# A mixture-of-experts stage in fp32r pairs: the low parts of the expert weights made behind the token lists, in expert order, with a wait for each slot

### What does this kernel compute?

```python
def _moe(x, gate, w1, w2, w3):          # x: (8, 256, 256), E = 4 experts, HIDDEN = 768
    xf = x.reshape(-1, D)
    probs = jax.nn.softmax(xf @ gate, axis=-1)
    w, idx = jax.lax.top_k(probs, 2)
    w = w / jnp.sum(w, axis=-1, keepdims=True)
    comb = jnp.einsum('nk,nke->ne', w, jax.nn.one_hot(idx, 4))
    out = jnp.zeros_like(xf)
    for e in range(4):
        h = jax.nn.silu(xf @ w1[e]) * (xf @ w3[e])
        out = out + comb[:, e:e + 1] * (h @ w2[e])
    return out.reshape(B, S, D)
```

### What does the change do?

The twelve pieces are listed by expert (both up pieces, then the down piece). VectorE gets six of them, numbers 0, 1, 2, 3, 6 and 9: all of expert 0 and the first up piece of the other three. GpSimd gets the other six: the second up piece and the down piece of experts 1, 2 and 3. Neither makes any before `slots_ready`. VectorE makes two after it, ahead of `x_low(0)`, two behind `x_low(0)`, and one at the end of each of the first two slots' work. GpSimd makes two behind the first three gathers, two in its slot 0 (between a gather and a scatter) and two in its slot 1. TensorE's waits for all low pieces go; instead, slots 0 to 3 wait ahead of UA and ahead of `down` for the pieces of experts up to their own number. For that to hold each expert must have at least one slot, so the count of each is raised to at least 1 in the same instruction that added 127.

```diff
-        PIECES = [(0, e, k) for e in range(NE) for k in range(KD)] + [(1, e, 0) for e in range(NE)]
-        BY_VECTOR = (1, 4, 6, 9, 11)
+        PIECES = [x for e in range(NE) for x in ((0, e, 0), (0, e, 1), (1, e, 0))]
+        BY_VECTOR = (0, 1, 2, 3, 6, 9)
         BY_POOL = [i for i in range(len(PIECES)) if i not in BY_VECTOR]
+        FIRST_LOWS = 4
+
+        def lows(e, part):
+
+            last = 3 * e + (1, 2)[part]
+            return sum(i <= last for i in BY_VECTOR), sum(i <= last for i in BY_POOL)
...
         @block.gpsimd
         def _(pool):
-            for n, i in enumerate(BY_POOL):
+            def low_piece(j):
+                i = BY_POOL[j]
                 pool.wait_ge(s["weights_high"], i + 1)
...
             for n in range(3):
                 gather(n)
+            low_piece(0)
+            low_piece(1)
             for n in range(SLOTS):
                 if n + 3 < SLOTS:
                     gather(n + 3)
+                for j in range(2 * n + 2, min(2 * n + 4, len(BY_POOL))):
+                    low_piece(j)
                 pool.wait_ge(s["rows_scaled"], n + 1)
...
+            def weights_ready(n, part):
+
+                by_vector, by_pool = lows(min(n, NE - 1), part)
+                if by_vector:
+                    pe.wait_ge(s["weights_low_by_vector"], by_vector)
+                if by_pool:
+                    pe.wait_ge(s["weights_low_by_pool"], by_pool)
+
             def up(n, e, bank, c0, ready):
+                if n < NE and c0 == 0:
+                    weights_ready(n, 0)
...
             def down(n, e):
                 if n >= 2:
                     pe.wait_ge(s["rows_scaled"], n - 1)
+                if n < NE:
+                    weights_ready(n, 1)
...
             pe.wait_ge(s["slots_ready"], 1)
-            pe.wait_ge(s["weights_low_by_pool"], len(BY_POOL))
-            pe.wait_ge(s["weights_low_by_vector"], len(BY_VECTOR))
             turn_x(0)
...
-            ch.link(dve.tensor_scalar(tiles[:], every[:, NT - 1], float(P - 1), None, ALU.add))
+            ch.link(dve.tensor_scalar(tiles[:], every[:, NT - 1], 1.0, float(P - 1), ALU.max, ALU.add))
...
-            for j in range(len(BY_VECTOR)):
-                low_piece(j)
             dve.wait_ge(s["lists_ready"], NE)
...
+            low_piece(0)
+            low_piece(1)
             x_low(0)
+            low_piece(2)
+            low_piece(3)
             for n in range(SLOTS + 1):
...
                 if n:
                     scale_rows(n - 1)
+                if n + FIRST_LOWS < len(BY_VECTOR):
+                    low_piece(n + FIRST_LOWS)
```

### Where does the old version spend its time?

The page is one execution under the profiler, slowest core; times in us unless marked ns, Lnnn a source line. Parts: engine busy times, 40 slices in busy tenths (PEclk is TensorE's granted clock), DMA queues, the critical chain, the costliest instruction groups (busy, mean ns, idle before and its releaser), DMA issues. The chain is left out here.

```text
span 1408.0 us, 25262 instructions
## 1 busy us (share of the span) xinstructions
PE 1253.5 (89%) x8404; PEld 1110.5 (79%) x8404; DVE 954.2 (68%) x2934; ACT 677.8 (48%) x1527; POOL 268.9 (19%) x282
## 2 busy tenths in 40 slices
PE   5889998999899898989999899899994369999997
PEld 4668988867799796769988877799894258888886
DVE  6867767776576687666767676576777955555553
ACT  3727627563564474536627563564574113333332
POOL 2001005110000431000015010000433313333332
PEclk9999999999999999999999999999996569999999
DMA  6026400010551001026400010651701002222221
GB/s 246 1 51 140 110 17 1 1 61 0 138 125 38 16 2 61 1 67 140 94 16 1 25 37 0 144 128 30 284 2 32 1 17 37 38 39 39 38 38 24
DMA packets 45661, 80.38 MB, mean 57 GB/s; under 512 B 8448, under 2 KB 18176, under 8 KB 45024
## 3 DMA queue, kind: packets, MB, share of 16 engines
q1 hardware_dynamic: 37376, 69.19, 18.2%
q0 software_dynamic: 6720, 9.18, 4.0%
q10 hardware_dynamic: 1440, 0.39, 0.1%
HBM read 28.01 MB, written 8.78 MB: 26 GB/s over the span
## 5 line engine op out<-in xcount | busy, mean ns | idle before, releaser
L1036 ACT ACTIVATE b_pp<-b_pp,b_nm 128x256 f32<-128x256 f32 x256 | 116.0, 501 | 83.6 <-DVE b_nm L1074 82.6
L912 PEld LDWEIGHTS bank<-b_va,b_pt 128*128 128x128 f32 x1024 | 128.8, 193 | 4.4
L912 PE MATMUL bank<-b_va,b_pt 128*128 128x65 f32 x1024 | 129.3, 270 | 0.0
L1371 PE MATMUL bank<-c_v,c_pt 128*128 128x68 f32 x768 | 102.1, 269 | 4.0 <-DVE c_pt L1597 3.5
L1371 PEld LDWEIGHTS bank<-c_v,c_pt 128*128 128x128 f32 x768 | 97.2, 191 | 7.8 <-DVE c_pt L1597 7.0
L1074 DVE CUSTOM_DVE_ANT_0 b_pp<-bank,mask 128x256 f32<-128x256 f32 x256 | 96.9, 417 | 0.0
L1878 ACT ACTIVATE e_th<-bank 128x512 f32<-128x512 f32 x35 | 21.0, 601 | 146.4 <-PE bank L102 146.4
L100 PE MATMUL bank<-e_up_low,e_xh 128*128 x210 | 89.7, 427 | 1.8 <-DVE e_xl L208 1.8
L197 PE MATMUL bank<-identr 128*128 128x512 f32 x274 | 76.2, 429 | 14.9 <-DVE a_cv L617 8.2
L1349 PE MATMUL bank<-c_kv,c_qv 128*128 128x128 f32 (+1 forms) x512 | 89.2, 298 | 0.0
L1589 DVE CUSTOM_DVE_ANT_0 c_pp<-bank,const 128x128 f32<-128x128 f32 (+1 forms) x256 | 80.0, 350 | 11.3 <-PE bank L1349 10.8
(11 more groups left out here) (403 smaller groups left out, 3673.4 us busy)
## 6 DMA issues: line engine op xcount, KB each, us to landing
b_kst<-b_kh SPq DMA_DIRECT2D x128, 128.0 KB, 2.3
k_low_twice<-b_kl SPq DMA_DIRECT2D x128, 128.0 KB, 2.4
b_qst<-b_ql SPq DMA_DIRECT2D x64, 128.0 KB, 2.4
raw_up<-in_w SPq DMA_DIRECT2D x4, 768.0 KB, 10.0
raw_down<-in_w SPq DMA_DIRECT2D x4, 768.0 KB, 12.1
XN<-in_x SPq DMA_DIRECT2D x5, 512.0 KB, 4.5
context<-in_ctxT SPq DMA_DIRECT2D x4, 512.0 KB, 5.9
mask<-in_mask SPq DMA_DIRECT2D x4, 512.0 KB, 6.7
```

What stands on the lines that cost most here:

```text
L912: ins = pe.matmul(O2[u % 2][:, at:at + VW], pt[:, n % 2, kt * S + qt * P:kt * S + (qt + 1) * P], va[:, b * QT + kt, 2 * j + hp, :], start= ...
L1036: act.activation(pp[:, n % 3, qt, :], pp[:, n % 3, qt, :], ACT.Exp, bias=nm[:, n % 4, qt:qt + 1], scale=-1.0).then_inc(s["probs_exp"], 1)
L1371: ins = pe.matmul(OB[u % 2][:, at:at + AKV * AVW], pt[:, n % 4, i * P:(i + 1) * P], v[:, b * QT + kt].rearrange("p a b -> p (a b)"), start ...
```

### How fast was the old version?

| | |
|---|---|
| median of 3 runs | 1405.26 us (1405.01 to 1407.26) |
| the profiled execution | 1409.84 us, its span 1408.0 us |
| PE busy | 1253.5 us, 89% |
| DVE busy | 954.2 us, 68% |
| ACT busy | 677.8 us, 48% |
| POOL busy | 268.9 us, 19% |

### Faster or slower?

Run time went down by 1.1%.

The changed kernel takes 1390.19 us in the median of 4 runs (1387.37 to 1391.25), against 1405.45 us for the kernel before (1405.01 to 1407.26). The ratio of the runs, with its 95% interval, is 0.9886 (0.9869 to 0.9903); the quotient of the two medians is 0.9891. So the kernel is 15 to 16 us or 1.1% faster. Applied to the 1405.26 us of the forecast, 0.9886 gives 1389.2 us, 0.3 us inside the upper end of the range; the median of 1390.2 us itself lies 0.7 us above it. The forecast was 1385.0. Run again beside another kernel (a_more) it gave 0.9871 (0.9856 to 0.9886), which is 18 us.

What follows compares the result with a forecast made beforehand. Bound: VectorE's chain before the slots, slowed by GpSimd's pieces, then TensorE alone. 20.5 + 5.8 - 3.8 - 2.0 - 0.4 = 20.1 us, from 1405.26 to about 1385.1, stated as 1385.0 us; range 1379.5 to 1389.5.

Steps and rivals of the forecast that it cites:

- Parts 1 and 2: Gate's chain without GpSimd's pieces: 20.5 us won; VectorE's pieces gone before the last list: 5.8 us won.
- Part 3: VectorE's pieces 0 and 1 behind the first gather: hidden ahead of slot 0, no loss if the gathers are not hurt.
- The upper bound drawn from the earlier trace rows, 1.5 us: Extra time for the first gather if indirect DMAs wait too: 1.5 us.
- Part 4: Ahead of slot 1: VectorE's pieces 2 and 3 alternate with GpSimd's first two; slot 1 starts 3.8 us late.
- The clock: TensorE's new 4.2 us gap ahead of slot 1 brings a stretch at 1.2 GHz: 2.0 us lost, bounds 0 and 2.6.
- Part 5: Remaining pieces in the slots: slot 3 waits for GpSimd's fifth piece behind the first scatter, about 0.4 us lost.
- one of the signs that the prediction named as showing it wrong: In the profile after: a TensorE gap at slots 2 or 3 longer than 1 us.
- The likeliest case: Whole kernel: 20.1 us won, profiled execution to 1389.7 us, median 1385.0 us; chance 0.55.
- the rival in which the indirect DMAs wait as well: First gather and the scatter behind piece 9 each take 1.5 us more: 1388 us; chance 0.14.
- VectorE did not keep the port: Rival, slots: VectorE's piece 3 goes before GpSimd's second, slot 1 late 0.4 us, slot 3 waits 2.5: 1382.5 us; chance 0.2.
- the slots did not hide everything: Rival: TensorE loses under 1 us in the first slots, gain over 25 us, 1379.5 to 1380 us; chance 0.06.
- operations with a PSUM operand never waited: Rival, slots 0 to 3: VectorE waits for GpSimd, PSUM operand or not; 31 us lost, about 1410 us; chance 0.03.

Runs made afterwards that it cites:

- a_more: The changed kernel, unaltered, run again beside another kernel on the same chip: 1390.2 us, ratio 0.9871 to the kernel before.
- e1: Changed kernel with GpSimd's six pieces put back ahead of the lists, VectorE's six left in the slots: 1401.7 us, ratio 0.9956 to the kernel before.
- e3: Changed kernel with VectorE's piece 0 ahead of its wait for the last list and piece 1 waiting until the first gather has landed: 1392.5 us.
- e6: Changed kernel with one edit, GpSimd's second piece waits until VectorE has made its third (piece 2): 1386.3 us, ratio 0.9854 to before.
- e7: Changed kernel with all twelve pieces made by VectorE and none by GpSimd: 1387.3 us, ratio 0.9860 to the kernel before.
- v2: e7 with VectorE's twelve pieces placed in its idle times: 1385.5 us, ratio 0.9842 to the kernel before.
- v3: v2 with VectorE's third piece waiting until the first gather has landed and later pieces moved: 1384.5 us, ratio 0.9837 to the kernel before.
- e4: Changed kernel with GpSimd's first piece waiting until VectorE has made its first four: 1387.5 us, ratio 0.9860 to the kernel before.
- e5: Changed kernel with the edits of e3 and e4 together: 1388.3 us, ratio 0.9862 to the kernel before.
- v1: Changed kernel with GpSimd's first piece where VectorE waits for the last list, its others behind VectorE's fourth: 1390.4 us, ratio 0.9867 to before.
- a_again: The changed kernel, unaltered, once more for a second trace: 1387.9 us in one run, 312.2 us of stage.

### Why was the prediction right in direction and 4 to 5 us too fast?

*Parts 1 and 2.* Right: 20.5 and 5.8 us forecast, 20.3 and 5.9 measured, and e1 shows both causes. The missing 0.2 us stand ahead of `comb_low`: 0.42 us of idle time where 0.22 was before. ScalarE's `ch_`, named as what could be late by a few tenths, ended at 1080.17, beside the last `e_slotf` (1080.22); whether it is what `comb_low` waited for isn't shown.

*Part 3, the first gather.* Wrong. It was put at nothing, "since an indirect DMA streams no tile through GpSimd", and it costs 1.4 us: it waits for VectorE's piece 0 to end, near 1108.0, and takes its usual 1.2 us from there (2.61 us from 1106.59). The upper bound drawn from the earlier trace rows, 1.5 us, was the value. The Trainium skill ("SBUF — State Buffer", Who interferes with whom) holds, as an inference, that `tensor_tensor` does not keep GpSimd from writing descriptors; 2.61 us beside a piece and 1.19 without one (e3) speak against it for an indirect DMA, and the measurement decides. Which part of the gather's work waits isn't shown; it also reads its offsets (`e_ids`) from SBUF, and no run has another kind of DMA there.

*Part 4.* The sum was right, the order wrong. VectorE's piece 2 did not go in between GpSimd's first two but behind both, and piece 3 with it. Slot 0 to slot 1 lost 3.5 us, 3.8 were forecast: piece 3 is the last of four pieces in either order, so the number did not depend on the step that was wrong, and that it came out is luck. e6, which lets pieces 2 and 3 both in ahead of GpSimd's second, starts slot 1 3.4 us sooner; most of that is lost again at slot 3, so with the clock up the order is worth 0.6 us of stage, and with it the gap in which the clock can fall.

*The clock.* 2.0 us forecast with bounds of 0 and 2.6; 2.4 and 2.7 in two traces, 0 in the third.

*Part 5.* Under-sized by the same mistake as part 3: the first scatter takes 2.88 us in place of 1.62, beside VectorE's last piece, so slot 3 waits 1.55 us and not 0.4. No run moves that piece away; the cause is read from the rows: the next scatter, with no piece beside it, takes 1.59 us, and in e7, v2 and v3, where the second one has a piece beside it too, that takes 2.85. A gap of over 1 us at slot 3 is one of the signs that the prediction named as showing it wrong.

The likeliest case went by 20.1 us; the stage shows 17.2. The missing 2.9 us are 1.4 for the gather, about 1.2 for the scatter and 0.5 for the clock, less 0.3 at slot 1, and 0.1 left over: the rival in which the indirect DMAs wait as well, given 0.14 and 1388 us. The time is in the range only because the range was drawn to that rival's bounds. Against the median, which was forecast 20.3 us lower and fell by 15 to 16 us in one comparison and 18 in the other, the rest of the miss is not assigned: the stage has one trace before, and the stages ahead of it differ by up to 5 us between traces. The other rivals fell: VectorE did not keep the port for two pieces in a row ahead of a waiting GpSimd piece, the slots did not hide everything, and operations with a PSUM operand never waited (in all traces, from 1060 to 1180 us, each has its usual length beside GpSimd's pieces: `gated` on 256 columns 0.42 us all 15 times, `x_low` 0.60 to 0.61 for its two halves all 24 times).

### What carries over to other kernels?

When two engines share a port, count a helper engine's work by what it holds up, not by its own idle time: six GpSimd pieces of 3.4 us cost more here than doing them on VectorE at 1.7 (1.4 us of stage with the clock up in both, and gaps in which the clock fell). Small operations in a dependent chain suffer most, one whole foreign instruction each. Before long work is put on GpSimd behind or beside its indirect DMAs, look for VectorE operations on two SBUF tiles beside them, and let one engine wait for the other where the order is free; put such operations where the in-order queue behind them is early.

### What did the runs show of the hardware?

A VectorE subtraction of 1536 columns that arrives while GpSimd is in a piece that started freely (3.4 to 3.5 us) was passed over by the next piece that was queued: 7.42, 7.39 and 7.50 us in the changed kernel, 6.97 in e3, 6.56 in e4, 5.15 in e5. In v1 (8.58) it began 0.05 us ahead of two GpSimd pieces and both passed it. One case in e4 went the other way: it came in the last 0.05 us of a free piece (1122.00), took 1.75, and the queued GpSimd piece took 5.11. Where the running GpSimd piece had itself waited (4.1 to 4.3 us), VectorE got in behind it: 2.50, 2.52 and 2.51 in the changed kernel, 4.49 in e3. But operations of 64 columns or one column got in at every border, also behind pieces that ran freely (e1). What decides is not settled; no run varies the width of the VectorE operation by itself.

Of VectorE's operations with one input, in SBUF, a `tensor_reduce` and a reciprocal did not wait beside a GpSimd piece (0.22 and 0.25 us in the kernel before), a cast of 36 columns did (0.64 us in v1 in place of 0.18). A gather does not hold up the VectorE piece behind the one that it waits for: in the changed kernel pieces 0 and 1 take 3.43 us together, and the gather does its 1.2 us of work beside piece 1. So "held for a whole instruction" fits the pieces, but not the gather.

The clock can stay up or fall in or right behind gaps of the same length: it fell with 3.56 us and stayed with 3.64 (a_again), it fell with 2.68 (e5) and stayed with 2.67 (e6). And an increment that GpSimd issues behind an indirect DMA came ahead of the DMA's own start in the profile: VectorE's piece, released by it, started at 1111.03 and the gather at 1111.16 in v2, at 1109.01 and 1109.14 in v1, and both gathers took 2.69 us.
